# DLRM tower on one core: the dense layer and unit 1's transposes moved in TensorE's order, and one table's last 128 rows fetched singly by SP

## The chip, the cores and the metric

The kernel runs on one core of one Trainium2 chip. The metric is the device time of one execution in microseconds; lower is better. Profiles are of one execution, times in them count from the start of its span.

## The reference

For a batch of 2048, sixteen ids per row choose one row of 16 floats in each of 16 embedding tables (1000 to 125000 rows). An interaction of these 256 numbers with `r_x0` gives `z`, and a small tower follows:

```python
e = jnp.stack([tbl_0[ids[:, 0]], ..., tbl_15[ids[:, 15]]], axis=1)      # 2048 x 16 x 16
A  = jnp.repeat(r_x0, 16, axis=1)                                        # 39 features, each 16 times
Bm = jnp.repeat(e, 39, axis=2).reshape(b, 16 * 39, 16)
z = jnp.einsum('bnh,bnd,nk,khd,kd->bkh', A, Bm, alpha, w, hv[..., 0])
h = jnp.concatenate([z.reshape(b, -1), dense_ctx], axis=1)               # 256 + 16 columns
h = jnp.maximum(h @ W_top1 + b_top1, 0.0)                                # 512
h = jnp.maximum(h @ W_top2 + b_top2, 0.0)                                # 256
y = h @ W_top3                                                           # 1
```

## The kernel before, in words

The batch is cut into eight steps of 256 rows. Steps 0 to 3 are one **unit** each (width 256), steps 4 to 7 are two units each (width 128), so units are 0 to 11 (`UNITS`, L103). Rows are also counted in groups of 128, of which there are 16; the last unit is group 15.

The six small tables are looked up at the start by matrix products: DVE makes one-hot matrices (L507), PE multiplies them with the tables (`lookup`, L564) and ACT keeps the result in `oh_t` (`keep`, L384; its counter is `oh_kept`). The ten large tables (`GATHERED`, L36) are gathered by POOL with one indirect DMA for each table and group (`gather`, L351), 160 in all, in the order of the units. Within units 10 and 11 they come in three chunks (`LAST_GATHERS`, L109: tables 2, 3, 6, 13; then 7, 8, 10, 11, 12; then 14), each with a semaphore of its own.

For a unit `u`, in the order of the data:

- `transpose_e(u)` (L587, matmuls of L596): PE waits for the unit's gathers and turns `e_nat` so that embedding columns lie on partitions; ACT copies the result to `e_t`. Units 10 and 11 do it per chunk (`transpose_chunk`, L600, L606).
- `spread_e(u, c)` for c = 0, 1, 2 (L608, L630): PE spreads `e_t` and `oh_t` over the partitions.
- DVE multiplies the spread values with X (L531), five products ("pieces") for each unit; two for c = 0, two for c = 1, one for c = 2 (two halves in the last unit). `prod` holds four pieces, so DVE's piece n waits for the contraction of piece n - 4.
- `contract(k, u)` for k = 0 to 4 (L633, L645): PE contracts a piece; the five add up in one bank. ACT copies the sum to `z` (`copy_z`, L416).
- `dense_layer(u)` (L650, L663) puts the 16 dense columns' share of the first layer in the banks of `first_layer(0, u)` and `first_layer(1, u)` (L665, L674), which add the share of `z`. `second_layer` (L678, L691) and `third_layer` (L696, L704) follow. ACT applies bias and ReLU between them and stores `y`.

PE executes in the order in which the calls are written: L730 to L740 for unit 0, `unit(u)` at L742 for units 1 to 9, and a list written out for units 10 and 11. There the tower of unit u - 1 is worked in between the steps of unit u. Four scratch banks `sc` go round in the order of `USES` (L131); ACT empties them in the order of `emptied_in` (L139).

SP issues all bulk transfers (L271 on): the indices of the small tables (L309), X (`load_x_nat`, L280), its transposed form to DRAM (`store_x_t`, L286), and from there with a broadcast to SBUF (`load_x`, L291, three for each step), and the weights `w1` and `w2` (L330, L331), which take the place of one-hot matrices and so wait for the last lookup. X is double-buffered by step, so `load_x(c, s)` waits for DVE's products of step s - 2 (L340):

```python
for s in range(2, STEPS):
    sp.wait_ge(x_t_out[s % 2], 16 * X_GROUPS * (s // 2 + 1))
    for c in range(3):
        sp.wait_ge(prod_ready, NPIECE * LAST_UNIT_OF[s - 2] + min(2 * (c + 1), NPIECE))
        load_x(c, s)
    if s + 2 < STEPS:
        store_x_t(s + 2)
        if s + 4 < STEPS:
            load_x_nat(s + 4)
```

## Time and profile before

| | |
|---|---|
| median of 3 runs | 223.7 us (223.62 to 223.75) |
| the profiled execution | 223.08 us, of which the span is 221.2 us |
| PE, weight loads on PE | busy 193.1 us (87%), 141.6 us (64%) |
| DVE, ACT | busy 145.8 us (66%), 54.3 us (25%) |
| POOL | busy 155.0 us (70%), in 160 gathers of 968 ns on average |
| mean granted TensorE clock | 0.977 of full speed |
| DMA | 44.12 MB moved, 199 GB/s on average |

The execution takes about 1.9 us more than its span, which is counted from the first to the last instruction. A busy PE is not a PE at its peak, since ends of matmuls are modelled. An idle engine matters only where another one waits for what it does next, so the busy shares name the candidates and the timelines tell which of them holds a given stretch.

### The profile page before, as it was taken

The page shows a single profiled execution, that of the slowest core. Times are in us where ns is not written, and L with a number is a line of the kernel's source. Part 1 is how long each engine was busy: PE and PEld are TensorE (multiplying, and loading weights), DVE is VectorE, ACT ScalarE, POOL GpSimd, SP SyncE. Part 2 cuts the span into 40 slices and gives each one's busy share as a digit, 9 for nine tenths or more (in the row PEclk, how much of TensorE's full clock was granted, in tenths as well). Part 3 has the DMA queues.
Part 4 walks back from the last instruction along what each step waited for, and adds up shares of the span by engine and source line. Part 5 has one row for each costly group of instructions (what it writes and reads, how often), then busy time and mean ns, then how long its engine had stood idle before and what let it go on. Part 6 is the DMA issues. An engine that isn't in the chain of part 4 may idle for free.

```text
span 221.2 us, 4930 instructions
## 1 busy us (share of the span) xinstructions
PE 193.1 (87%) x2082; PEld 141.6 (64%) x2082; DVE 145.8 (66%) x158; ACT 54.3 (25%) x154; POOL 155.0 (70%) x164
## 2 busy tenths in 40 slices
PE   0098989989569899997999799999999989999986
PEld 0065548844235485784586388878786969779864
DVE  3499999999998916169629909391827365563450
ACT  3200270331310131411131041414141323223214
POOL 4777777777777777777777777777777777777200
PEclk9999999999955999999999999999999999999999
DMA  6769999999987999999589978999915950100000
GB/s 168 212 183 362 375 259 259 283 202 345 352 171 139 246 331 290 192 308 314 117 200 402 191 133 317 216 180 360 217 15 179 303 113 6 12 6 10 6 0 0
DMA packets 36477, 44.12 MB, mean 199 GB/s; under 512 B 26684, under 2 KB 30024, under 8 KB 33224
## 3 DMA queue, kind: packets, MB, share of 16 engines
q1 hardware_dynamic: 30800, 41.36, 64.7%
q0 software_dynamic: 5120, 1.32, 5.8%
q10 hardware_dynamic: 536, 1.13, 1.5%
q8 instruction: 16, 0.26, 0.5%
q14 instruction: 5, 0.04, 0.1%
HBM read 38.52 MB, written 5.28 MB: 198 GB/s over the span
## 4 chain that ended last, share of the span: by engine, by line
POOL 57%; issue 25%; PE 11%; DVE 5%; DMA 2%; ACT 0%; DVEq 0%
POOL e_nat L351 57%; DVE prod L531 5%; PE bank L645 3%; PE bank L691 3%; PE bank L674 2%; PE bank L630 2%; DMA e_nat<-in_tbl_dram,ids 1%; PE bank L663 1%; DMA ids<-in_ids_dram 1%; PE bank L704 1%; PE bank L606 0%; DVEq L154 0%; ACT z L416 0%; ACT y L445 0%
## 5 line engine op out<-in xcount | busy, mean ns | idle before, releaser
L351 POOL DMA_INDIRECT e_nat<-in_tbl_dram,ids x160 | 154.8, 968 | 51.0 <-issue 48.5
L531 DVE TENSOR_TENSOR prod<-x_odd,bank 128x1024 f32<-128x1024 f32 (+2 forms) x31 | 45.6, 1525 | 34.5 <-issue 27.1
L531 DVE TENSOR_TENSOR prod<-x_even,bank 128x1024 f32<-128x1024 f32 (+1 forms) x30 | 45.3, 1571 | 26.0 <-issue 24.6
L645 PE MATMUL bank<-prod,c_all 128*32 128x128 f32 (+1 forms) x960 | 45.3, 321 | 6.0 <-DVE prod L531 5.8
L564 PE MATMUL bank<-late,small_parts 125*64 125x512 bf16 x216 | 35.7, 409 | 13.6 <-DVE late L507 12.5
L645 PEld LDWEIGHTS bank<-prod,c_all 128*32 128x32 f32 x960 | 25.0, 111 | 21.5 <-DVE prod L531 10.3
L507 DVE TENSOR_SCALAR late<-x_odd,const 125x2048 bf16<-125x2048 f16 x54 | 36.4, 744 | 1.8 <-DMA x_odd<-idx 1.4
L564 PEld LDWEIGHTS bank<-late,small_parts 125*64 125x64 bf16 x216 | 19.2, 116 | 25.7 <-issue 13.2
L674 PE MATMUL bank<-z,late 128*128 128x128 f32 (+1 forms) x192 | 32.7, 316 | 1.6 <-ACT z L416 1.2
L674 PEld LDWEIGHTS bank<-z,late 128*128 128x128 f32 x192 | 27.0, 191 | 6.6 <-ACT z L416 5.3
L691 PE MATMUL bank<-h,late 128*128 128x128 f32 (+1 forms) x192 | 30.6, 312 | 0.0
L691 PEld LDWEIGHTS bank<-h,late 128*128 128x128 f32 x192 | 26.9, 191 | 1.9
L630 PE MATMUL bank<-e_t,sel_e 112*128 112x128 f32 (+4 forms) x96 | 24.1, 350 | 0.0
L630 PEld LDWEIGHTS bank<-e_t,sel_e 112*128 112x128 f32 (+2 forms) x96 | 15.5, 200 | 4.3 <-issue 2.5
L416 ACT ACTIVATE z<-bank 128x256 f32<-128x256 f32 (+1 forms) x12 | 5.5, 454 | 51.4 <-PE bank L645 51.4
L630 PE MATMUL bank<-oh_t,sel_o 128*128 128x128 bf16 (+1 forms) x84 | 16.8, 247 | 0.0
L431 ACT ACTIVATE h<-bank,vectors 128x128 f32<-128x128 f32 (+1 forms) x24 | 9.7, 402 | 19.0 <-PE bank L674 19.0
L438 ACT ACTIVATE h<-bank,vectors 128x128 f32<-128x128 f32 (+1 forms) x11 | 4.5, 405 | 32.6 <-PE bank L691 32.6
L384 ACT ACTIVATE oh_t<-bank 128x512 bf16<-128x512 f32 x12 | 6.2, 603 | 22.6 <-PE bank L564 22.5
L481 DVE STREAM_TRANSPOSE x_t<-x_nat 128x512 f32<-128x512 f32 x16 | 10.9, 683 | 0.0
L663 PE MATMUL bank<-dense 16*128 16x128 f32 (+1 forms) x96 | 10.2, 330 | 0.0
L630 PEld LDWEIGHTS bank<-oh_t,sel_o 128*128 128x128 bf16 x84 | 8.2, 101 | 2.6 <-issue 0.6
(40 smaller groups left out, 104.3 us busy)
## 6 DMA issues: line engine op xcount, KB each, us to landing
x_even<-x_by_f SPq DMA_DIRECT2D x12, 1024.0 KB, 8.8
x_odd<-x_by_f SPq DMA_DIRECT2D x12, 1024.0 KB, 9.9
x_by_f<-x_t SPq DMA_DIRECT2D x32, 160.0 KB
x_nat<-in_r_x_dram SPq DMA_DIRECT2D x8, 624.0 KB, 6.4
e_nat<-in_tbl_dram,ids POOLq DMA_INDIRECT x160, 2.3
x_odd<-idx SPq DMA_DIRECT2D x4, 512.0 KB, 7.4
prod<-in_sel_a_dram SPq DMA_DIRECT2D x1, 1280.0 KB, 11.6
x_odd<-idx ACTq DMA_DIRECT2D x2, 512.0 KB, 4.4
```

Source lines behind the costliest of these rows:

```text
L351: nc.gpsimd.indirect_dma_start(e_nat[:, g, n * D:(n + 1) * D], None, T[f"tbl_{t}"], bass.IndirectOffsetOnAxis(ap=ids[:, g, t:t + 1], axis= ...
L384: nc.scalar.activation(oh_t[:, n, g * 512:(g + 1) * 512], LOOKUP_BANK[n][g][:], ACT.Copy).then_inc(oh_kept, 1)
L431: nc.scalar.activation(h1[:, m, 0:wd], src[:, 0:wd], ACT.Relu, bias=b1[:, m:m + 1])
L481: nc.vector.transpose(x_t[u][:, 0:16, :, j], x_nat[u][:, j, 0:4 * P].rearrange("p (c r a) -> p c a r", c=2, a=2)).then_inc(x_turned[u], 1)
L507: nc.vector.tensor_scalar(onehot[n % NOH][0:VP, :], idx[DENSE.index(t)][0:VP, :], vocab_row[0:VP, row:row + 1], None, ALU.is_equal).then_i ...
L531: nc.vector.tensor_tensor(into[:, h:h + rows], x[:, h:h + rows], e, ALU.mult).then_inc(prod_ready, 1)
L564: ins = nc.tensor.matmul(LOOKUP_BANK[pair][g][64 * side:64 * side + 64, :], parts, onehot[n % NOH][0:VP, g * 512:(g + 1) * 512], start=c = ...
L630: ins = nc.tensor.matmul(e_rep[c][:, l * W:l * W + wd], sel, e, start=n == 0, stop=n == len(terms) - 1)
L645: ins = nc.tensor.matmul(zp[32 * q:32 * q + 32, half * W:half * W + wd], c_all[:, k, pair, :], piece[n % NPR][:, pair * wd:(pair + 1) * wd ...
L663: nc.tensor.matmul(dst[g][:, mm * W:mm * W + wd], dense[rows, w_at:w_at + P], dense[rows, b], start=mm == 0, stop=False)
L674: ins = nc.tensor.matmul(sc[k][:, mm * W:mm * W + wd], w1[:, a, cols], z[:, a, 0:wd], start=False, stop=mm == 1 and a == 1)
L691: ins = nc.tensor.matmul(dst[m][:, m * W:m * W + wd], w2[:, c, m * P:(m + 1) * P], h1[:, c, 0:wd], start=c == 0 and (m == 0 or u == LAST), ...
```

## The change

Two things change. First, PE's order. In unit 0 the dense layer comes right behind the spreads, then contractions 1 and 2, and only then unit 1's transposes, which lose their own wait on `oh_kept`; banks go round in the new order. In `unit(u)` (units 1 to 9) the dense layer comes ahead of contraction 3 in place of behind it, and in units of width 256 the third layer of unit u - 1 comes ahead of contraction 4. Second, POOL leaves out the gather of table 2 for group 15 (one of the first four of unit 11), and SP fetches these 128 rows one at a time: it loads the 128 ids into one partition, reads four at a time into registers and issues one DMA of 16 floats for each. The rows are dealt over nine places between SP's other transfers: 8, 8, 12, 16, 16, 16, 16, 20 and 16.

```diff
+FETCHED, FETCHES = (STEPS * SUB - 1, 2), [8, 8, 12, 16, 16, 16, 16, 20, 16]
...
     if u == 0:
-        return [("eT", 0), ("eT", 1), ("a0", 0), ("a1", 0)]
+        return [("eT", 0), ("a0", 0), ("a1", 0), ("eT", 1)]
...
+def third_layer_last(u):
+    return UNITS[u][2] == P
...
-    before = [("y", u - 2)] if 2 <= u <= BY_CHUNK[0] else []
+    before = [("y", u - 2)] if 2 <= u <= BY_CHUNK[0] and third_layer_last(u - 1) else []
...
-        return before + [a0] + ([("eT", u)] if u > 1 else []) + [a1, b]
+        return before + [a0] + ([("eT", u)] if u > 1 else []) + [a1, b] + ([] if third_layer_last(u) else [y])
...
+            def fetch(place):
+                g, t = FETCHED
+                n, first = GATHERED.index(t), sum(FETCHES[:place])
+                for p in range(first, first + FETCHES[place], 4):
+                    _, four = nc.values_load_multi_w_load_instructions(fetch_ids[0:1, p:p + 4], engines=(mybir.EngineType.SP,), min_val=0,
+                                                                       max_val=VOCAB[t] - 1,
+                                                                       skip_runtime_bounds_check_because="the DMA checks its own bounds")
+                    for j, row in enumerate(four):
+                        sp.dma_start(e_nat[p + j:p + j + 1, g, n * D:(n + 1) * D], T[f"tbl_{t}"][bass.ds(row, 1), :]).then_inc(fetched, 16)
...
             sp.dma_start(vectors[:], T["vectors"]).then_inc(vectors_in, 16)
+            g, t = FETCHED
+            sp.dma_start(fetch_ids[:], T["ids"][g * P:g * P + P, t:t + 1].rearrange("p o -> o p"),
+                         allow_slow_non_contiguous=True).then_inc(fetch_ids_in, 16)
+            sp.wait_ge(fetch_ids_in, 16)
+            fetch(0)
...
                 load_x(c, 1)
+            fetch(1)
...
             load_x(2, 1)
+            fetch(2)
...
                     load_x(c, s)
+                fetch(s + 1)
                 if s + 2 < STEPS:
...
-                        gather(SUB * s + at // P, t, gathered_chunk[u][c])
+                        if (SUB * s + at // P, t) != FETCHED:
+                            gather(SUB * s + at // P, t, gathered_chunk[u][c])
...
                 pe.wait_ge(gathered[u], 16 * len(GATHERED) * (wd // P))
-                if u == 1:
-
-                    pe.wait_ge(oh_kept, 4 * (NPAIR - 1) + 1)
...
+                group = SUB * s + at // P
                 for landed in range(c + 1):
-                    pe.wait_ge(gathered_chunk[u][landed], 16 * len(LAST_GATHERS[landed]))
+                    pe.wait_ge(gathered_chunk[u][landed], 16 * sum((group, t) != FETCHED for t in LAST_GATHERS[landed]))
+                    if (group, FETCHED[1]) == FETCHED and FETCHED[1] in LAST_GATHERS[landed]:
+                        pe.wait_ge(fetched, 16 * P)
...
             spread_e(0, 2)
+            dense_layer(0)
+            contract(1, 0)
+            contract(2, 0)
             transpose_e(1)
-            contract(1, 0)
+            contract(3, 0)
             spread_e(1, 0)
-            contract(2, 0)
+            contract(4, 0)
             spread_e(1, 1)
-            contract(3, 0)
-            dense_layer(0)
-            contract(4, 0)
...
-                for k in range(4):
+                for k in range(3):
                     contract(k, u)
                 dense_layer(u)
+                contract(3, u)
+                if not third_layer_last(u):
+                    third_layer(u - 1)
                 contract(4, u)
-                third_layer(u - 1)
+                if third_layer_last(u):
+                    third_layer(u - 1)
```

PE's instructions behind the first contraction and the spreads of unit 0, before (L596 are unit 1's transposes, L645 contractions of eight matmuls each, L630 spreads, L663 the dense layer):

```order
L630 MATMUL bank<-oh_t,sel_o 128x256
L596 MATMUL bank<-const,e_nat 80x128 x2
L596 MATMUL bank<-const,e_nat 112x128 x2
L645 MATMUL bank<-prod,c_all 32x256 x8
L630 MATMUL bank<-e_t,sel_e 128x256
L630 MATMUL bank<-oh_t,sel_o 128x256 x2
L630 MATMUL bank<-e_t,sel_e 128x256
L630 MATMUL bank<-oh_t,sel_o 128x256 x2
L645 MATMUL bank<-prod,c_all 32x256 x8
```

The same place in the changed kernel (L625 transposes, L677 contractions, L662 spreads, L695 dense layer):

```order
L662 MATMUL bank<-oh_t,sel_o 128x256
L695 MATMUL bank<-dense 128x256 x4
L677 MATMUL bank<-prod,c_all 32x256 x16
L625 MATMUL bank<-const,e_nat 80x128 x2
L625 MATMUL bank<-const,e_nat 112x128 x2
L677 MATMUL bank<-prod,c_all 32x256 x8
L662 MATMUL bank<-e_t,sel_e 128x256
L662 MATMUL bank<-oh_t,sel_o 128x256 x2
```

The dense layer and two contractions now stand between the spreads of unit 0 and the transposes of unit 1.

SP's queue in the changed kernel between two parts of X of step 1 (L304) and the weights (L359); the row `TENSOR_LOAD` reads four ids, and each `DMA e_nat` is one fetched row:

```order
L304 DMA x_odd<-x_by_f 128x1x2048 [waits oh_ready1]
L316 TENSOR_LOAD fetch_ids
L320 ISA
L320 DMA e_nat<-in_tbl_dram 1x16
L320 ISA
L320 DMA e_nat<-in_tbl_dram 1x16
L320 ISA
L320 DMA e_nat<-in_tbl_dram 1x16
L320 ISA
L320 DMA e_nat<-in_tbl_dram 1x16
L316 TENSOR_LOAD fetch_ids
```

Before, the weights' load followed the first of these rows directly; now two such groups of four stand between them, and 32 groups in the whole queue.

## Rows read from the trace of the kernel before

**Rows 1.** The page: busy shares, granted clock and DMA in 40 slices
```profile
PEclk9999999999955999999999999999999999999999
DMA  6769999999987999999589978999915950100000
```

**Rows 2.** Timeline of POOL: start us, us, instruction, [idle before]
```profile
55.53 0.94 POOL L351 DMA_INDIRECT e_nat<-in_tbl_dram,ids  x1 [0.30 <-issue]
...
80.52 0.94 POOL L351 DMA_INDIRECT e_nat<-in_tbl_dram,ids  x1 [0.30 <-issue]
...
105.50 0.94 POOL L351 DMA_INDIRECT e_nat<-in_tbl_dram,ids  x1 [0.30 <-issue]
...
155.43 0.94 POOL L351 DMA_INDIRECT e_nat<-in_tbl_dram,ids  x1 [0.30 <-issue]
...
180.41 0.94 POOL L351 DMA_INDIRECT e_nat<-in_tbl_dram,ids  x1 [0.30 <-issue]
...
204.12 0.94 POOL L351 DMA_INDIRECT e_nat<-in_tbl_dram,ids  x1 [0.30 <-issue]
205.37 0.94 POOL L351 DMA_INDIRECT e_nat<-in_tbl_dram,ids  x1 [0.30 <-issue]
```

**Rows 3.** DMA issues of 190 to 206 us: issues, median us to landing
```profile
e_nat<-in_tbl_dram,ids POOLq DMA_INDIRECT x14, 2.3
```

**Rows 4.** Timeline of PE, units 1 to 3, same columns as POOL's
```profile
62.89 1.07 PE L596 MATMUL bank<-const,e_nat 128*80 128x128 f32 x4 [4.54 <-DMA e_nat<-in_tbl_dram,ids]
...
92.27 0.60 PE L596 MATMUL bank<-const,e_nat 128*80 128x128 f32 x4
...
110.81 0.60 PE L596 MATMUL bank<-const,e_nat 128*80 128x128 f32 x4
```

**Rows 5.** Timeline of PE, last units
```profile
162.43 0.41 PE L596 MATMUL bank<-const,e_nat 128*80 128x128 f32 x2 [0.29 <-DMA e_nat<-in_tbl_dram,ids]
...
183.06 0.41 PE L596 MATMUL bank<-const,e_nat 128*80 128x128 f32 x2
...
191.07 0.65 PE L645 MATMUL bank<-prod,c_all 128*32 128x128 f32 x16
...
208.03 0.27 PE L606 MATMUL bank<-const,e_nat 128*112 128x128 f32 x1
...
210.83 0.31 PE L606 MATMUL bank<-const,e_nat 128*80 128x128 f32 x1
...
218.65 0.73 PE L704 MATMUL bank<-h,vectors 128*1 128x128 f32 x4
```

**Rows 6.** Stretches: busy us of each engine, granted clock, DMA share, GB/s
```profile
63.00:72.00 9.00, 9.00 (x48) 4.53 (x49) 7.99 (x11) 0.65 (x2) 6.84 (x8) 0.51 0.72 145
```

**Rows 7.** Timeline of DVE
```profile
57.91 6.68 DVE L531 TENSOR_TENSOR prod<-x_even,bank 128x2048 f32<-128x2048 f32 x3 [0.32 <-PE bank L630]
...
68.79 4.48 DVE L531 TENSOR_TENSOR prod<-x_odd,bank 128x2048 f32<-128x2048 f32 x2 [1.01 <-issue]
...
85.18 2.29 DVE L531 TENSOR_TENSOR prod<-x_odd,bank 128x2048 f32<-128x2048 f32 x1 [7.02 <-PE bank L645]
...
185.19 5.74 DVE L531 TENSOR_TENSOR prod<-x_even,bank 128x1024 f32<-128x1024 f32 x5 [4.49 <-issue]
```

**Rows 8.** Timeline of SP's queue: start us, us in issuing, transfers
```profile
2.71 1.84 SPq L303 DMA_DIRECT2D vectors<-in_vectors_dram  x1
11.94 0.67 SPq L280 DMA_DIRECT2D x_nat<-in_r_x_dram  x1
...
50.06 1.17 SPq L291 DMA_DIRECT2D x_odd<-x_by_f  x2
54.93 0.36 SPq L330 DMA_DIRECT2D late<-in_W_top_z_dram  x1
...
147.19 2.81 SPq L291 DMA_DIRECT2D x_even<-x_by_f  x3
166.99 3.88 SPq L291 DMA_DIRECT2D x_odd<-x_by_f  x3
```

More of the change, by code:

```diff
@@ L99 @@
 assert LAST_OF_PAIR[1] < FIRST_E_AFTER and all(n < NPAIR - 1 for c, n in OH_TERMS if c == 0)
+FETCHED, FETCHES = (STEPS * SUB - 1, 2), [8, 8, 12, 16, 16, 16, 16, 20, 16]
+assert sum(FETCHES) == P and len(FETCHES) == 3 + STEPS - 2
 WHOLE = 4
@@ L186, in interaction_tower @@
         dense = sb("dense", [DENSE_AT[-1] + D, B + N1 // 2])
+        fetch_ids = sb("fetch_ids", [1, P], I32)
         ids = sb("ids", [P, STEPS * SUB, NT], I32)
@@ L244, in interaction_tower @@
         gathered_chunk = {u: [sem(f"gathered{u}_{c}") for c in range(3)] for u in BY_CHUNK}
+        fetched, fetch_ids_in = sem("fetched"), sem("fetch_ids_in")
         dense_in = sem("dense_in")
```

## The prediction

> **What bounds the kernel now.** Start with the page's slices [rows 1]: no engine is saturated, TensorE (PE) runs at full clock but for two slices near 61 to 72 us, and the DMA engines are busy until about 185 us and nearly idle behind that. So the timelines have to say what holds each stretch, and the question at every unit is which comes later: PE arriving at the transposes of that unit's gathered embeddings, or the gathers landing.
>
> GpSimd (POOL) does nothing but gather, and the starts tell its pace [rows 2]. The gather at 55.53 us is the 40th and the one at 205.37 the 160th and last, so one costs (205.37 - 55.53) / 120 = 1.249 us, 0.94 of it busy. It never waits for another engine. Ten gathers feed a half unit and twenty a whole one: unit 1 is complete with the 40th, unit 2 with the 60th (80.52), unit 3 with the 80th (105.50), unit 7 with the 120th (155.43), unit 9 with the 140th (180.41). How long a gather takes to land depends on the other traffic. Where the engines are nearly idle the median is 2.3 us [rows 3]. At unit 1 PE waits 4.54 us and starts at 62.89, which is 7.4 us behind the issue at 55.53 [rows 2, 4]; at unit 7 it starts at 162.43 with a wait of 0.29 us, 7.0 us behind the issue at 155.43 [rows 2, 5].
>
> Now hold PE's starts against that [rows 2, 4, 5]. Unit 2: 92.27, against 80.52 + 2.3 = 82.8 at the earliest; it is late by itself. Unit 3: 110.81 against 107.8. Unit 9: 183.06 against 182.7. The last unit takes its gathers in three chunks, and PE reaches the last two at 208.03 and 210.83. They are complete at 204.12 + 2.3 = 206.4 and 205.37 + 2.3 = 207.7. **From unit 9 to the end nothing waits for POOL**: that stretch is PE work with DVE in its loop, from 183.06 to 219.38, or 36.3 us [rows 5]. Up to unit 9, POOL and PE run neck and neck, with POOL a floor that no reordering of PE moves.
>
> **The change, part by part.**
>
> *One gather fewer on POOL.* The table 2 gather of the last group was among the last ten, so units 0 to 10 get their rows when they did. The last unit's second and third chunks come 1.25 us earlier, 205.2 and 206.5, but PE comes at 208.03 and 210.83. Worth 0 on the path: the cover is PE's own 1.6 us of lateness at the second chunk. If something brought PE forward by more than that, the gather would start to pay.
>
> *The first unit.* Before, transposes for unit 1 stood ahead of pieces 2 to 5 of unit 0's contraction, so PE sat idle for 4.54 us and then ran at half clock: over 63 to 72 us the granted clock is 0.51 [rows 4, 6], that is 1.2 instead of 2.4 GHz. Now the dense layer (some 1.1 us at this unit) and two contractions (1.07 us each at full clock) fill the wait; DVE's third product ends near 57.91 + 6.68/3 = 60.1, so PE works until about 61.2 and idles 1.7 us instead of 4.5. I expect the clock to stay up. DVE is free at 67.8 (it started its next product at 68.79 after 1.01 us of idle time) [rows 7], so the next two pairs end near 76.8. Its fifth product of unit 1 waited 7.02 us for PE, until 85.18. At full clock the chain ahead of it is z, first layer (3.7), second layer (3.6), spread (0.9) and one contraction (1.0), from about 67.5, hence about 77. So PE and DVE gain some 8 us here, and PE reaches unit 2's transposes near 84 instead of 92.27. **It is then held.** The 60th gather lands between 82.8 and 80.52 + 7.4 = 87.9, and unit 3 at 107.8 or later, while PE would come at 86 + 18.5 = 104.5 (18.5 is 110.81 - 92.27, a whole unit). What is left of 8 us at unit 3 is 110.81 less 107.8 to 112.9, that is a gain of 3.0 to a loss of 2.1. At unit 9 the floor is 182.7 against 183.06: **at most 0.36 us is left**. I take 0.3, since there the traffic of the last X transfers is just over.
>
> *The dense part moved ahead of the fourth contraction.* It fills the wait for DVE before that contraction; but the fifth then still waits for DVE. For unit 9, DVE's five products end at 185.19 + 5.74 = 190.93 and the fifth contraction started at 191.07 [rows 5, 7]. Gain 0.1 us. Units before 9 gain the same, and lose it to the floor. In whole units the third layer also slips before the last contraction, where PE waits for DVE anyway: 0.
>
> *SP's 128 fetches.* These are 32 register loads and 128 transfers, plus one for the indices. An issue by SP takes from 0.36 us (one transfer) to 1.17 / 2 = 0.59 us [rows 8]. No row has a register load; it lies between nothing and the shortest round trip, about 2.3 us as a gather lands [rows 3]. So four rows cost 1.4 to 4.7 us, one row 0.36 to 1.2. I take 0.47 for the issue and 0.8 us a load, 0.67 us a row, nearer the low end because a load from SBUF moves 16 bytes; 86 us in all. The Trainium skill (DMA: Bandwidth & Descriptors, Latency and other measured facts) gives a floor of about 600 ns to a tensor load; by it the sum would be 0.62 us a row and 79 us. No row of this profile shows one.
>
> What is queued behind them on SP? At the start SP is free from 2.71 + 1.84 = 4.55 to 11.94 us [rows 8]; the index load takes 0.5 to issue and about 2.3 to land, and 8 rows 5.4, so the loads of X and of the one-hot indices leave about 0.8 us late. Between 50.06 + 1.17 = 51.2 and 54.93 come 8 rows, 5.4 us in a hole of 3.7: the two weight matrices leave 1.7 us late. Both are covered by the 4 us that PE is ahead of the gathers behind unit 2. In the steady part the tightest place is the last one that holds up X: 20 rows, 13.4 us, between the loads of step 6, which have left at 147.19 + 2.81 = 150.0, and those of step 7, which left from 166.99 on [rows 8]. That fits with 3.6 us to spare. Cost on the path 0, if a row stays under 0.85 us.
>
> *Sum.* -0.3 (unit 9's transposes) - 0.1 (its last contraction) + 0 + 0 = **-0.4 us** against the profiled execution of 223.08 us. That execution lies 0.6 us under the median of the runs, 223.7; the same step from the median gives **223.3 us**. A measurement of this kernel can tell about 0.2%, or 0.45 us, from no change, so this forecast is just inside "same".
>
> **Rivals.**
>
> *SP is late and X with it (slower).* If a row costs 0.9 us or more, 16 to 20 rows take 14 to 18 us a step. Two things follow. The loads of step 7 leave after 166.99, so their traffic, which dies out near 182, still runs when unit 9's last gather is issued at 180.41. Then that lands as at unit 7, 7.0 us behind its issue: 187.4 instead of 183.0, up to +4.4 us; 2 us of lateness gives about +2. And at 1.0 us a row the X of each step itself misses its unit by 2 to 5 us. The price is +1.5 to +5, 225.2 to 228.7 us. For it: SP's issues stretch under traffic (3.88 us for three at 166.99, against 0.36 for one [rows 8]). Against: most fetches stand where SP only waits. It decides from 0.85 us a row. Chance 0.22. A rule of the Trainium skill points the same way (DMA: Bandwidth & Descriptors, Why a DMA increments its semaphore by 16 and not by 1): a contiguous row is spread over up to 16 engines, so 64 bytes would become 16 pieces of four bytes and every fetch would touch every queue.
>
> *The clock falls at a later wait (slower).* PE now idles where it did not: up to 4 us at unit 2 and 3 to 6 us at unit 3. The one wait of this length in the trace, 4.54 us, was followed by 9 us at 1.2 GHz [rows 4, 6]. At unit 3 this delays the first spread, thus DVE, by some 3.3 us (seven microseconds of PE work instead of 3.7 between transposes and DVE's start). Unit 4 then starts near 110.2 + 18.5 + 3.3 = 132, and from there to unit 9 PE needs about 52.6 us: 184.6, so +1.5, 225.2 us. For it: the same length of wait. Against: the slack of later units, and a clock that falls at unit 2 is paid from the wait at unit 3. Chance 0.15. The Trainium skill (TensorE: Matmul & The Clock Gate, What's actually happening) has it that the throttled clock is the default and activity lifts it; the trace agrees with 0.51 after that wait.
>
> *The floor is lower than I read it (faster).* If transfers of X leave earlier, because units 4 to 7 start earlier, the landings of units 7 to 9 shorten too, and the tail keeps a little more; with the pace of POOL as it is this gives -0.5 to -1.0, 222.7 to 223.2 us. More than that would need PE ahead at the last unit, where the missing gather would pay up to 1.25. Chance 0.25.
>
> *The fetches displace nothing and the reordering does nothing:* 223.5 to 224.0. It is part of my forecast's case, which has 0.38 in all (222.9 to 224.1 is its own range).
>
> **How the numbers follow.** Faster by over 0.2%: 0.27 (the lower floor, and a bit of the forecast's own case). Within 0.2%: 0.35. Slower: 0.22 + 0.15, with 0.01 of the rest: 0.38. The range starts at 222.8, which leaves out little of the faster case, and runs to 227.0, which leaves out the worst of a late SP.
>
> **What would show it.** At the first unit: no half clock between 61 and 72 us, and DVE's fifth product of unit 1 near 77. At units 2 and 3: PE waiting several microseconds for gathers (if not, the early gain is not there). At unit 9: transposes at 182.7 to 183.1; later by two or more with X traffic still running means SP was late, later with a half clock means the second rival. SP: 0.6 to 0.7 us a row, and the last X loads near 167. In the last unit: no wait for gathers or fetched rows. I am wrong if the stretch from unit 9's transposes to the end is not 36.2 us, or if POOL's pace moves.

## The result: 1.2% slower, and the profile after

The changed kernel takes 226.25 us in the median of 6 runs (225.88 to 227.5), the kernel before 223.8 us beside it; the ratio is 1.0123 with a 95% interval of 1.0094 to 1.0151. The forecast was 223.3 us. Executions of one kernel scatter here by several microseconds (the kernel before from 222.4 to 229 us over the study, and rarely more), so the ratios below leave out the executions that lie more than 1.5% above the fastest of their kernel, which is why a ratio can differ from that of two medians.

The page of the changed kernel, to be held against [rows 1]:

```profile
span 224.1 us, 5348 instructions
...
PE 190.7 (85%) x2082; PEld 140.9 (63%) x2082; DVE 145.4 (65%) x158; ACT 54.8 (24%) x154; POOL 155.6 (69%) x163
...
PEclk9999999999999998599999999999999999999999
DMA  6769999999977999998399779989607930000000
```

The engines' busy times are nearly as before (PE 190.7 against 193.1 us, the others within 0.7), and the span is 2.9 us longer (224.1 against 221.2 us). The half clock of before, near 61 to 72 us, is gone; a new one stands from 88 to 94 us, at the end of a wait of 5.70 us and behind it.

TensorE's transposes of gathered embeddings, units 1 to 3 and 7 to 9 (compare [rows 4, 5]; the bracket is the idle time before them):

```profile
62.37 0.63 PE L625 MATMUL bank<-const,e_nat 128*80 128x128 f32 x4 [0.51 <-DMA e_nat<-in_tbl_dram,ids]
...
90.26 1.07 PE L625 MATMUL bank<-const,e_nat 128*80 128x128 f32 x4 [5.70 <-DMA e_nat<-in_tbl_dram,ids]
...
111.00 0.60 PE L625 MATMUL bank<-const,e_nat 128*80 128x128 f32 x4
...
163.90 0.41 PE L625 MATMUL bank<-const,e_nat 128*80 128x128 f32 x2 [1.84 <-DMA e_nat<-in_tbl_dram,ids]
...
174.29 0.41 PE L625 MATMUL bank<-const,e_nat 128*80 128x128 f32 x2 [0.15 <-DMA e_nat<-in_tbl_dram,ids]
...
185.98 0.41 PE L625 MATMUL bank<-const,e_nat 128*80 128x128 f32 x2 [1.46 <-DMA e_nat<-in_tbl_dram,ids]
```

From unit 9's transposes to the end of the span it is 224.1 - 185.98 = 38.1 us; before it was 221.2 - 183.06 = 38.1 us. **The whole loss lies ahead of unit 9's transposes**, which start 2.92 us later and wait for a gather.

DVE in unit 1, unit 2 and unit 9 (compare [rows 7]):

```profile
68.23 11.04 DVE L563 TENSOR_TENSOR prod<-x_odd,bank 128x2048 f32<-128x2048 f32 x5
...
96.25 11.08 DVE L563 TENSOR_TENSOR prod<-x_even,bank 128x2048 f32<-128x2048 f32 x5 [15.38 <-issue]
...
188.11 5.74 DVE L563 TENSOR_TENSOR prod<-x_even,bank 128x1024 f32<-128x1024 f32 x5 [5.95 <-issue]
```

Its five products of unit 1 run through from 68.23 to 79.27 us without the 7.02 us wait of before. So the early gain is there: PE is ready for unit 2 at 84.6 (90.26 less 5.70 of waiting) where it came at 92.27. It is then given back in one piece, since unit 2's gathers land at 90.2, later than the forecast's latest (87.9), and unit 3 starts at 111.00 against 110.81.

POOL at the 40th and the 140th gather, and SP's queue (compare [rows 2, 8]):

```profile
56.73 0.94 POOL L382 DMA_INDIRECT e_nat<-in_tbl_dram,ids  x1 [0.30 <-issue]
...
181.88 0.94 POOL L382 DMA_INDIRECT e_nat<-in_tbl_dram,ids  x1 [0.30 <-issue]
```

```profile
5.57 0.71 SPq L328 DMA_DIRECT2D fetch_ids<-in_ids_dram  x1
8.78 3.86 SPq L320 DMA_DIRECT2D e_nat<-in_tbl_dram  x8
12.74 0.64 SPq L293 DMA_DIRECT2D x_nat<-in_r_x_dram  x1
...
52.01 4.30 SPq L320 DMA_DIRECT2D e_nat<-in_tbl_dram  x8
56.36 0.37 SPq L359 DMA_DIRECT2D late<-in_W_top_z_dram  x1
...
79.10 8.46 SPq L320 DMA_DIRECT2D e_nat<-in_tbl_dram  x16
...
168.46 3.88 SPq L304 DMA_DIRECT2D x_odd<-x_by_f  x3
173.32 8.66 SPq L320 DMA_DIRECT2D e_nat<-in_tbl_dram  x16
```

SP needs 8.46 / 16 = 0.53 us a row and is not the late one at the loads of X of step 7: its rows before them end at 161.97 (151.11 + 10.86, not shown), and the loads leave at 168.46 because DVE's products of unit 7 are later, by the same 1.47 us as unit 7's transposes. Four rows with no register load among them:

```profile
160.48 1.50 SPq L320 DMA_DIRECT2D e_nat<-in_tbl_dram  x4
```

That is 1.50 / 4 = 0.375 us a row, so the three register loads among the sixteen take (8.46 - 6.0) / 3 = 0.8 us each, with the register work around them.

### The profile page after: what moved, and what is told of

Same layout as the page of the kernel before. It is cut to its first block and busy times, and to the rows that moved or that the text cites. A ratio compares the mean times of both kernels' runs of the same rounds, so it can differ in the third digit from the quotient of the medians.

```text
span 224.1 us, 5348 instructions
## 1 busy us (share of the span) xinstructions
PE 190.7 (85%) x2082; PEld 140.9 (63%) x2082; DVE 145.4 (65%) x158; ACT 54.8 (24%) x154; POOL 155.6 (69%) x163
## 3 DMA queue, kind: packets, MB, share of 16 engines
q1 hardware_dynamic: 31200, 41.37, 63.5%
## 5 line engine op out<-in xcount | busy, mean ns | idle before, releaser
L596 PE MATMUL bank<-late,small_parts 125*64 125x512 bf16 x216 | 35.2, 400 | 14.9 <-DVE late L539 13.6
L677 PE MATMUL bank<-prod,c_all 128*32 128x128 f32 (+1 forms) x960 | 44.0, 313 | 3.8 <-DVE prod L563 3.7
L706 PE MATMUL bank<-z,late 128*128 128x128 f32 (+1 forms) x192 | 34.4, 326 | 3.1 <-ACT z L448 2.7
L677 PEld LDWEIGHTS bank<-prod,c_all 128*32 128x32 f32 x960 | 24.7, 109 | 18.5 <-DVE prod L563 8.8
L596 PEld LDWEIGHTS bank<-late,small_parts 125*64 125x64 bf16 x216 | 18.6, 114 | 27.0 <-issue 14.0
L706 PEld LDWEIGHTS bank<-z,late 128*128 128x128 f32 x192 | 28.1, 197 | 8.2 <-ACT z L448 6.4
L662 PE MATMUL bank<-e_t,sel_e 112*128 112x128 f32 (+4 forms) x96 | 22.6, 334 | 0.0
L662 PEld LDWEIGHTS bank<-e_t,sel_e 112*128 112x128 f32 (+2 forms) x96 | 14.9, 192 | 3.5 <-issue 1.4
L662 PE MATMUL bank<-oh_t,sel_o 128*128 128x128 bf16 (+1 forms) x84 | 16.1, 238 | 0.0
L625 PE MATMUL bank<-const,e_nat 128*80 128x128 f32 (+1 forms) x28 | 5.3, 300 | 9.7 <-DMA e_nat<-in_tbl_dram,ids 9.7
L625 PEld LDWEIGHTS bank<-const,e_nat 128*80 128x80 f32 (+1 forms) x28 | 3.1, 135 | 11.8 <-DMA e_nat<-in_tbl_dram,ids 11.1
(40 smaller groups left out, 114.0 us busy)
```

The costliest lines, as they stand in the source:

```text
L596: ins = nc.tensor.matmul(LOOKUP_BANK[pair][g][64 * side:64 * side + 64, :], parts, onehot[n % NOH][0:VP, g * 512:(g + 1) * 512], start=c = ...
L625: ins = nc.tensor.transpose(dst[0:E_ROWS[w], w * W + j * P:w * W + (j + 1) * P], e_nat[:, SUB * s + at // P + j, E_COL0[w]:E_COL0[w] + E_R ...
L662: ins = nc.tensor.matmul(e_rep[c][:, l * W:l * W + wd], sel, e, start=n == 0, stop=n == len(terms) - 1)
L677: ins = nc.tensor.matmul(zp[32 * q:32 * q + 32, half * W:half * W + wd], c_all[:, k, pair, :], piece[n % NPR][:, pair * wd:(pair + 1) * wd ...
L706: ins = nc.tensor.matmul(sc[k][:, mm * W:mm * W + wd], w1[:, a, cols], z[:, a, 0:wd], start=False, stop=mm == 1 and a == 1)
```

## The experiments

All were compared with the kernel before on the chip on which they ran. Short names are those of the runs. "T9" below is the start of unit 9's transposes on PE, "X7" the issue of the first load of X of step 7.

### The order alone, twice (e1, e9)

SP fetches nothing and POOL gathers all 160:

```diff
-FETCHED, FETCHES = (STEPS * SUB - 1, 2), [8, 8, 12, 16, 16, 16, 16, 20, 16]
+FETCHED, FETCHES = (-1, 2), ...
-            sp.dma_start(fetch_ids[:], ...)
-            sp.wait_ge(fetch_ids_in, 16)
-            fetch(0)
...
-            fetch(1)
...
-            fetch(2)
...
-                fetch(s + 1)
```

> TensorE's new order alone; POOL keeps all 160 gathers and SP fetches nothing. Theory A (the fetches cost the time: they slow POOL's pace early by some 1.5 us and lengthen the landing of unit 9's last gather by another 1.4): POOL's last gather starts near 205.4 us, unit 9's transposes start near 182.7 to 183.1, the time is 223.3 to 223.7 us. Rival B (the new order costs it: PE reaches its units earlier or later and X's transfers of step 7 collide with unit 9's gathers): unit 9's transposes come near 185 and the time is 225 to 226.5 us although POOL keeps its pace.

Measured: ratio 0.9886 (0.9816 to 0.9955), but from three executions only, at 222.3 to 223.2 us, so it was measured once more:

> The new order alone once more, as the yardstick of the three beside it. Theory A: unit 3's last gather lands 3.5 to 5 us and unit 9's 2.4 to 3.2 us behind its issue; most executions 222.3 to 223.5 us, 0.3 to 1% under the kernel before.

Ratio 0.9984 (0.994 to 1.0028), lowest execution 222.69 us. So the new order alone costs nothing and gains at most a little; theory A holds in kind. The transposes of units 3, 7 and 9 in e1:

```profile
109.50 0.64 PE L617 MATMUL bank<-const,e_nat 128*80 128x128 f32 x4 [0.77 <-DMA e_nat<-in_tbl_dram,ids]
...
161.65 0.41 PE L617 MATMUL bank<-const,e_nat 128*80 128x128 f32 x2 [1.06 <-DMA e_nat<-in_tbl_dram,ids]
...
183.26 0.41 PE L617 MATMUL bank<-const,e_nat 128*80 128x128 f32 x2
```

T9 is 183.26 us, and PE arrived just as the rows did (the last landing is recorded at 183.21). The profiled execution of e9 took 226.19 us and shows what the second rival described, at another unit. PE waits 4.24 us at unit 8, and the granted clock behind it is 0.66 over five microseconds (third number from the right; the next one is the busy share of the DMA engines):

```profile
175.01 0.41 PE L617 MATMUL bank<-const,e_nat 128*80 128x128 f32 x2 [4.24 <-DMA e_nat<-in_tbl_dram,ids]
...
186.20 0.38 PE L617 MATMUL bank<-const,e_nat 128*80 128x128 f32 x2
```

```profile
175.00:180.00 5.00, 4.99 (x31) 4.74 (x32) 1.75 (x2) 1.06 (x4) 3.77 (x4) 0.66 0.47 91
```

### The fetches alone (e2)

PE's order as before, POOL and SP as in the changed kernel.

```diff
-        return [("eT", 0), ("a0", 0), ("a1", 0), ("eT", 1)]
+        return [("eT", 0), ("eT", 1), ("a0", 0), ("a1", 0)]
...
-                for k in range(3):
+                for k in range(4):
                     contract(k, u)
                 dense_layer(u)
-                contract(3, u)
...
```

> SP's fetches and POOL's missing gather alone, TensorE in the order of before. Theory A: POOL is late by 1.2 to 1.5 us at its 140th gather, unit 9's transposes come at 185 to 186, the time is 225.5 to 226.5 us. Rival B: the time is that of before within 0.5 us, 223.3 to 224.2.

Ratio 1.0101 (1.0061 to 1.014), median 226.96 us. The fetches bring the loss, the order does not. But POOL's 140th gather was issued at 180.89 us here, half a microsecond late and not 1.2 to 1.5: this part of theory A fell.

```profile
112.66 1.08 PE L628 MATMUL bank<-const,e_nat 128*80 128x128 f32 x4 [6.59 <-DMA e_nat<-in_tbl_dram,ids]
...
188.10 0.38 PE L628 MATMUL bank<-const,e_nat 128*80 128x128 f32 x2
```

In this execution unit 3's rows came at 112.6, PE had waited 6.59 us, and the granted clock was 0.86 from there to unit 4; unit 9 was late by PE's own work.

### The rows in one plain transfer (e3)

POOL's gather is left out as in the change, and the 128 rows come as one transfer of the table's first rows. The rows used are not those of the ids.

```diff
+            sp.dma_start(e_nat[:, g, n * D:(n + 1) * D], T[f"tbl_{t}"][0:P, :]).then_inc(fetched, 16)
...
                     if (group, FETCHED[1]) == FETCHED and FETCHED[1] in LAST_GATHERS[landed]:
-                        pe.wait_ge(fetched, 16 * P)
+                        pe.wait_ge(fetched, 16)
```

> The changed kernel, but the 128 rows come in one plain transfer of the first 128 rows of table 2 instead of by their ids, so this part of the result is not the reference's; no register loads, no single fetches, 159 gathers on POOL. Theory A: as the new order alone, 223.3 to 223.7 us, since the missing gather frees only the last unit, for which PE is late anyway. Rival C (POOL's missing gather pays once the fetches are gone): 1 us or more faster than the new order alone, 222.5 us or less.

Ratio 0.9963 (0.9923 to 1.0002), lowest 222.58 us: as the order alone. The missing gather by itself is worth nothing that can be measured, as forecast, so rival C falls.

### Nothing of the fetches at the start (e4)

```diff
-FETCHED, FETCHES = (STEPS * SUB - 1, 2), [8, 8, 12, 16, 16, 16, 16, 20, 16]
+FETCHED, FETCHES = (STEPS * SUB - 1, 2), [0, 8, 12, 16, 16, 20, 20, 20, 16]
...
             load_dense()
+            sp.dma_start(fetch_ids[:], ...).then_inc(fetch_ids_in, 16)
...
+            sp.wait_ge(fetch_ids_in, 16)
             fetch(1)
```

> The changed kernel with nothing of the fetches in the first 28 us: the id load stands behind the dense loads and the first eight rows go to places 6, 7 and later (0, 8, 12, 16, 16, 20, 20, 20, 16). If the early part of POOL's delay (0.9 us at its 4th gather, 0.5 at its 21st) comes from the fetches and the id load at the start, POOL is late by under 0.6 us at gather 140 and the time falls by 1 to 1.5 us to 224.7 to 225.2. If that delay has another cause (more instructions to bring in, or chance from run to run), the time stays at 225.9 to 226.4.

Ratio 1.0083 (1.0049 to 1.0117), median 226.28 us. POOL's 140th gather is at 180.65 us, in time, and the kernel is as slow as the changed one within the intervals. I had expected 1 to 1.5 us less if POOL was in time. POOL's delay in the changed kernel's profile (1.5 us) was therefore not what makes the change slow.

### The changed kernel again, and the last sixteen rows moved (e5, e6, e7)

e5 is the changed kernel. e6 has no fetch at the last place, e7 holds the last 16 back until unit 9 is under way:

```diff
-FETCHED, FETCHES = (STEPS * SUB - 1, 2), [8, 8, 12, 16, 16, 16, 16, 20, 16]
+FETCHED, FETCHES = (STEPS * SUB - 1, 2), [8, 8, 12, 16, 20, 20, 20, 24, 0]      # e6
```

```diff
                     load_x(c, s)
+                if s == STEPS - 1:
+                    sp.wait_ge(prod_ready, NPIECE * (LAST - 2) + 1)      # e7
                 fetch(s + 1)
```

> The changed kernel once more, on the same chip as the three beside it, as their yardstick. Both theories: 225.9 to 226.5 us, unit 9's last gather lands 4 us or more behind its issue. If POOL's early delay (its 140th gather at 181.9 us instead of 180.4) was a matter of one execution, that gather is at 180.4 to 181.0 here, and the time is nearer 225.

> The changed kernel with the fetches dealt 8, 8, 12, 16, 20, 20, 20, 24, 0: none between the loads of X of step 7 and unit 9's transposes. Theory A (the 16 fetches issued at 173 us stand in the queue behind X together with unit 9's gathers and delay the last of them): its landing falls from 4 to 5 us behind the issue to 2.5 to 3.2, unit 9's transposes come at 183 to 184, the time falls by 1.2 to 2 us against the changed kernel. Rival D (128 fetches cost by their number, wherever they stand): no change within 0.5 us.

> The changed kernel, but SP issues the last 16 fetches only when DVE has made the first product of unit 9, hence after unit 9's transposes. Theory A: as with none at the last place, 1.2 to 2 us under the changed kernel, with the same dealing of the others. Rival D: as the changed kernel. The last rows are issued at 186 to 195 us and needed at 203, so neither theory expects a new wait.

Ratios: e5 1.0098 (1.006 to 1.0137), e6 1.0041 (0.9997 to 1.0085, so 0.4% may be left or nothing), e7 0.9997 (0.9956 to 1.0038). **Moving 16 of 128 rows by fourteen microseconds (e7) takes the loss away**, within intervals of 0.4%, and rival D falls. Unit 9's transposes and SP's last issues, first of e5, then of e7:

```profile
112.13 0.63 PE L625 MATMUL bank<-const,e_nat 128*80 128x128 f32 x4 [3.47 <-DMA e_nat<-in_tbl_dram,ids]
...
132.32 0.38 PE L625 MATMUL bank<-const,e_nat 128*80 128x128 f32 x2
...
186.79 0.41 PE L625 MATMUL bank<-const,e_nat 128*80 128x128 f32 x2 [1.64 <-DMA e_nat<-in_tbl_dram,ids]
```

```profile
169.35 3.88 SPq L304 DMA_DIRECT2D x_odd<-x_by_f  x3
174.22 8.65 SPq L320 DMA_DIRECT2D e_nat<-in_tbl_dram  x16
```

```profile
111.55 0.63 PE L627 MATMUL bank<-const,e_nat 128*80 128x128 f32 x4 [3.14 <-DMA e_nat<-in_tbl_dram,ids]
...
130.06 0.38 PE L627 MATMUL bank<-const,e_nat 128*80 128x128 f32 x2
...
163.47 0.42 PE L627 MATMUL bank<-const,e_nat 128*80 128x128 f32 x2 [0.83 <-DMA e_nat<-in_tbl_dram,ids]
...
184.07 0.41 PE L627 MATMUL bank<-const,e_nat 128*80 128x128 f32 x2 [0.24 <-DMA e_nat<-in_tbl_dram,ids]
```

```profile
168.02 3.88 SPq L304 DMA_DIRECT2D x_odd<-x_by_f  x3
188.11 8.73 SPq L320 DMA_DIRECT2D e_nat<-in_tbl_dram  x16
```

In e5 POOL issued its 140th gather at 180.62 us, as early as before, and T9 is 186.79 all the same: 6.2 us behind it, where it was 2.65 before. So e5 settles that the loss does not need a late POOL.

The two profiles differ by 2.72 us at T9, and the moved rows cannot account for all of it. X7, which leaves ahead of them, differs by 1.33 us already: from unit 3's transposes to unit 4's PE took 20.19 us in e5 at a granted clock of 0.92, and 18.51 us in e7 at 1.00. That is the second rival's half clock, behind a wait of 3.47 us at unit 3. The rest, 1.39 us, is the rows' own.

### Sixteen single fetches and nothing else (e10)

The order alone, one plain transfer for 112 rows, and 16 fetches at the last place only (again not the reference's rows):

```diff
+            sp.dma_start(e_nat[0:rest, g, n * D:(n + 1) * D], T[f"tbl_{t}"][0:rest, :]).then_inc(fetched, 16)
...
-                fetch(s + 1)
+                if s == STEPS - 1:
+                    fetch(s + 1)
```

> The new order, 112 of the 128 rows in one plain transfer of the first rows of table 2 (so that part is not the reference's), and only the last 16 fetched one at a time, at the last place, behind the loads of X of step 7. Theory A: these 16 alone bring most of the delay at unit 9: its last gather lands 4 us or more behind its issue (2.5 to 3.2 without), its transposes come at 184.5 or later, and the time is 1 to 2.5 us over the new order alone, while unit 3's lag stays at 3.5 to 5 us. Rival D (it is the number of fetches, not this place): unit 9's lag stays under 3.3 us and the time within 0.5 us of the new order alone.

Ratio 1.0043 (1.0001 to 1.0085) against 0.9984 for the order alone in the same comparison; lowest execution 223.68 against 222.69 us. The intervals overlap, so the reading rests on the profile:

```profile
109.77 0.63 PE L626 MATMUL bank<-const,e_nat 128*80 128x128 f32 x4 [1.00 <-DMA e_nat<-in_tbl_dram,ids]
...
184.37 0.41 PE L626 MATMUL bank<-const,e_nat 128*80 128x128 f32 x2 [1.78 <-DMA e_nat<-in_tbl_dram,ids]
```

```profile
166.77 3.88 SPq L304 DMA_DIRECT2D x_odd<-x_by_f  x3
171.66 8.44 SPq L320 DMA_DIRECT2D e_nat<-in_tbl_dram  x16
```

Units 3 and 7 are as in e1, X7 is at 166.77 as before, POOL's 140th gather at 180.39, and yet PE waits 1.78 us for the gathers and T9 is 184.37. The DMA engines are all but idle in that stretch, with the fetches (e10, first) and without (e1, second); the column behind the clock is their busy share:

```profile
180.00:182.00 2.00, 1.63 (x25) 1.26 (x26) 0.21 (x1) 0.63 (x2) 1.38 (x3) 1.00 0.10 19
182.00:184.00 2.00, 0.59 (x6) 0.40 (x4) 0.00 (x0) 0.62 (x2) 1.53 (x2) 1.00 0.09 9
```

```profile
180.00:182.00 2.00, 1.60 (x38) 1.02 (x36) 0.94 (x1) 0.29 (x1) 1.39 (x3) 1.00 0.11 13
182.00:184.00 2.00, 1.91 (x16) 1.71 (x16) 0.00 (x0) 1.02 (x5) 1.70 (x2) 1.00 0.13 9
```

A share of 0.10 against 0.11: not bandwidth, but something that the gather's completion has to wait its turn for.

What that is stands in the trace's semaphore events, which no view prints one by one. Each fetched row raises its semaphore twice, some 0.42 us behind its issue and once more when it has landed. In e10 the sixteen rows' packets of 64 bytes ran at 179.36 to 180.83 us, and the packets of the gather issued at 180.39 were through by 182.5. The landings that were still to come, in us (R a row, G one of unit 9's gathers; left out are unit 10's gathers and, before 182.8, landings of unit 9's that came within 0.1 us of one another):

```text
182.48 R  182.67 R  182.85 G  183.04 R  183.22 R  183.41 G  183.59 R  183.78 R  183.96 G  184.14 R  184.33 G
```

They come in single file, 0.18 to 0.19 us apart, and PE starts at 184.37, behind the last G. The changed kernel's profile ends in the same way (unit 10's left out again): 185.00 R, 185.20 R, 185.39 R, 185.57 G, 185.75 R, 185.94 G, and T9 is 185.98. Over the whole of e5, 72 of the 122 gaps between two recorded landings of rows are 0.18 to 0.20 us, 27 are 0.36 to 0.38, and none is shorter than 0.18. Sixteen rows so put 16 x 0.185 = 3.0 us into a line in which some of the gathers' landings stand too.

### One plain transfer at that place (e13)

> The new order, and all 128 rows in one plain transfer of the first rows of table 2 (not the reference's rows), issued at the last place, right behind the loads of X of step 7; no single fetches. If it is the 16 separate transfers that hold unit 9's last gather, this one transfer of 128 rows leaves its lag at 2.4 to 3.3 us and the time with the new order alone. If any small transfer behind X does it, the lag is 3.9 us or more, as with the 16 fetches.

The edit is that of e3, with the transfer behind `load_x` of step 7 (not the reference's rows). Ratio 0.9996 (0.996 to 1.0033); one execution of the twelve took 635.6 us and is left out. In the profiled execution the last landing event of unit 9's gathers is at 182.89 us, 2.25 us behind the issue at 180.64; T9 itself was set by PE (186.31, behind a wait of 2.29 us at unit 8 and a half clock). The landings of this one transfer are not in single file: sixteen of them came between 179.28 and 181.62, some only 0.01 us apart. X7 was early in this execution (165.99), so its landing alone would be weak evidence, 0.6 us ahead of what 17.5 us behind X7 would give; with the ratio and the line of landings in e10 it is enough: one transfer of 128 rows at this place does no harm that can be measured. The separate ones do.

### Fetching where it could pay, and safer places (e8, e11, e12)

e8 and e12 fetch for group 13, so that the missing gather is one that unit 9 waits for; e11 keeps group 15:

```diff
-FETCHED, FETCHES = (STEPS * SUB - 1, 2), [8, 8, 12, 16, 16, 16, 16, 20, 16]
+FETCHED, FETCHES = (STEPS * SUB - 3, 2), [8, 8, 12, 16, 20, 20, 20, 24, 0]      # e8
+FETCHED, FETCHES = (STEPS * SUB - 3, 2), [8, 12, 20, 24, 0, 32, 32, 0, 0]       # e12
+FETCHED, FETCHES = (STEPS * SUB - 1, 2), [8, 12, 16, 16, 0, 24, 24, 0, 28]      # e11, with e7's wait
```

> The fetched rows are those of table 2 for group 13 (unit 9) instead of group 15, dealt 8, 8, 12, 16, 20, 20, 20, 24, 0; POOL's missing gather now is one that unit 9 waits for. Theory A: POOL's last gather for unit 9 is issued 1.25 us earlier, near 179.4, its landing is inside X's traffic of step 7 (over at 180 to 182), so of the 1.25 us some 0.5 to 1.2 arrive: 221.5 to 222.8 us, under the new order alone. Rival E (unit 9 is held by the end of X's traffic and not by POOL): unit 9's transposes stay at 182.7 to 183.3 and the time is that of the new order alone, 222.3 to 223.5.

> The changed kernel with the fetches dealt 8, 12, 16, 16, 0, 24, 24, 0, 28, the last 28 only once DVE has made the first product of unit 9: none stands behind X while units 3, 7 or 9 wait for gathers. Theory A: lags of units 3 and 9 as with the new order alone (3.5 to 5 and 2.4 to 3.2 us), the time within 0.5 us of it, 2.5 to 3.5 us under the changed kernel. Rival D: 224.5 us or more. Rival F (the last unit, freed by POOL's missing gather, has a hidden wait that shows now): under the new order alone by more than 0.5 us.

> Rows of table 2 fetched for group 13 (unit 9), dealt 8, 12, 20, 24, 0, 32, 32, 0, 0. Theory A: unit 9's last gather is issued 1.25 us earlier and nothing of SP's stands in its way, so unit 9's transposes come at 181.5 to 182.5 us and the time is 0.5 to 1.2 us under the new order alone, under both kernels. Rival E (PE itself, or X's traffic, holds unit 9): transposes no earlier than 182.7, no gain against the new order alone. The 32 fetches at the sixth place push X of step 6 to about 160 us; if that is too late, unit 8 starts after 175 and the time rises by a microsecond or more.

Ratios: e8 1.0038 (0.9992 to 1.0084), e11 1.0131 (1.0071 to 1.019), e12 1.0109 (1.004 to 1.0179). All three expectations were wrong. e8 issued unit 9's last gather at 179.95 and it landed at 184.42, but PE itself came at 185.17: it had waited for unit 3's rows until 112.66 and run at a clock of 0.93 behind it, so the earlier gather was never put to the test. e11 was meant to be harmless and is the worst. Its SP queue and PE at unit 3 show why:

```profile
84.07 8.84 SPq L320 DMA_DIRECT2D e_nat<-in_tbl_dram  x16
...
98.69 2.26 SPq L304 DMA_DIRECT2D x_odd<-x_by_f  x3
```

```profile
114.31 1.07 PE L627 MATMUL bank<-const,e_nat 128*80 128x128 f32 x4 [8.65 <-DMA e_nat<-in_tbl_dram,ids]
...
187.94 0.38 PE L627 MATMUL bank<-const,e_nat 128*80 128x128 f32 x2
```

The fetches ahead of it pushed X of step 3 from the 93 us of before to 98.69, so that its traffic ran on top of unit 3's gathers: the 3 MB were through at 114.0 us (107.9 before), and the last gather, issued at 105.93, landed at 114.27. PE waited 8.65 us there, more than in any other run. A place is safe or not by what it pushes behind it as much as by what it stands behind. e12 does the same to X of step 6, which leaves at 167.19 instead of 147.19, as its own expectation had warned.

### Each half of the new order (e14, e15)

Both edits against the kernel before:

```diff
-                for k in range(4):                # e15 has this part of the change alone
+                for k in range(3):
...
-            transpose_e(1)                        # e14 has this part alone
-            contract(1, 0)
+            dense_layer(0)
+            contract(1, 0)
+            contract(2, 0)
+            transpose_e(1)
```

> Only the order of unit 0 is new; the dense part and the third layer stand as before, POOL gathers all, SP fetches nothing. Theory A: unit 2's transposes wait for gathers near 88 us instead of starting at 92, and by unit 3 nothing is left; time within 0.5 us of the kernel before, undisturbed executions 222.7 to 223.7.

> Only the dense part and the third layer are moved within the units; unit 0 is as before. Theory A: 0.1 us for each unit, lost where gathers hold the unit, so within 0.3 us of the kernel before.

e14: 1.001 (0.9969 to 1.005). e15: 0.9973 (0.9936 to 1.0009), lowest 222.78 us. Both are "no change" by their intervals, as expected.

## Why the prediction was wrong

The step that failed is the term for SP's fetches: "Cost on the path 0, if a row stays under 0.85 us." A row took 0.53 us, and the fetches cost 1% all the same.

From T9 to the end of the span it is 38.1 to 38.2 us in every profile of the study but e11's and e12's (39.1; in e11 PE waits another 0.8 us at the last unit, whose fetched rows were issued late, and in e12 unit 9 starts at half clock), so the time is T9 plus a constant, as the forecast had it (its 36.2 us count to the end of the last matmul, and are 36.2 in the changed kernel too). T9 is the later of PE's own arrival and the landing of unit 9's last gather. In the executions in which PE did not come later than that landing, T9 goes with the issue of step 7's X and with what SP queued behind it:

| run | X7 issued, us | T9, us | T9 - X7 |
|---|---|---|---|
| before | 166.99 | 183.06 | 16.1 (2.65 us behind its last gather's issue, near the gather's own floor) |
| e15 | 166.74 | 182.84 | 16.1 (2.4 us behind it, the same) |
| e3 | 168.25 | 184.26 | 16.0 |
| e7 | 168.02 | 184.07 | 16.1 |
| e6 | 169.19 | 185.50 | 16.3 |
| e1 | 166.21 | 183.26 | 17.1 (2.6 us behind its issue: the gather's own floor) |
| after, 16 single fetches behind X | 168.46 | 185.98 | 17.5 |
| e5, the same | 169.35 | 186.79 | 17.4 |
| e4, the same | 168.08 | 185.59 | 17.5 |
| e10, the same | 166.77 | 184.37 | 17.6 |

So the 2.92 us of the two profiles are 1.47 us of a later X7 and 1.45 us of the sixteen fetches behind it (17.52 - 16.07). The first part belongs to that execution: POOL issued unit 7's last gather 1.42 us later (156.85 against 155.43), and it took 7.0 us to land in both. X7 came late without any fetches too, at 168.25 in e3 and 169.45 in e14.

The table is steadier than the rest of the study. In the runs left out PE came after the landing, and there the last gather landed 13.7 to 14.9 us behind X7 without rows behind it (e8, e11, e14) and 15.5 with them (e2), with X7 at 169.5 to 172.3; in e9 and e13, with X7 near 165.5, it landed 2.3 us behind its own issue. So the 1.4 to 1.6 us hold for the executions shown. What carries the account is that they agree with e5 against e7 and e10 against e9 in the ratios (1.0% and 0.6% apart, each give or take 0.6) and with the line of landings.

- **The first unit: right.** The clock stayed up, DVE ran on (its fifth product of unit 1 at 77.0, forecast 77), PE was at unit 2 near 84.6 (forecast 84), and nothing of it was left at unit 3. Unit 2's landing was taken too early (at most 87.9; it was 88.0 to 89.2 in e1, e3 to e10, e13 and e14, and 90.2 in the changed kernel's profile); the half clock behind that longer wait left nothing at unit 3 in the changed kernel (111.00).
- **The missing gather: right,** worth nothing (e3), since POOL does not hold the last unit.
- **The dense part: right in kind.** e15 gives no change within its interval; 0.1 us cannot be told by these runs.
- **SP's fetches: the step that failed.** The text priced a row at 0.67 us, and measured was 0.53. They cost 1% (e2, e5) although SP kept up. I counted them as time of the issuing queue alone. I left out that they also stand in the transfer queues, behind 3 MB of X and beside POOL's gathers, of which the last one counts for the unit: their landings go in single file, 0.185 us each, and hold up the gathers' (e10).
- **The rival "SP is late" named the right place and nearly the right size** (1.5 to 5 us, by unit 9's last gather landing in X's traffic), but with a false condition. Where X7 was late it was not because SP was busy with rows but because PE and DVE were later at units 3 to 7. Part of that goes with the fetches: unit 3's last gather lands 6.0 to 6.7 us behind its issue in e2 and e4 to e8, and 3.5 to 4.6 us in e1, e3, e9, e10 and e13 to e15, with at most 16 single fetches and those far behind. The line of landings is there too: in e5 110.79 G, 110.97 R, 111.16 R, 111.35 R, 111.54 G, 111.91 G, 112.08 G, and PE starts unit 3 at 112.13. The changed kernel's own profile is an exception at unit 3 (landing 3.5 us behind its issue, start at 111.00, by PE): its rows there had landed by 109.53. It had POOL late by 1.5 us instead, which e4 and e5 show to be a matter of that execution.
- **The rule of the Trainium skill beside that rival** (DMA: Bandwidth & Descriptors, Why a DMA increments its semaphore by 16 and not by 1), as I applied it, would have cut each row into 16 pieces. The trace speaks against it: the SP queue has 31200 packets against 30800, and of the 400 new ones 256 belong to the 128 rows, one of 64 bytes and one of four for each (the other 144 load the ids). So a row was not cut up. That the landings follow one another at 0.185 us is shown (e10, e5); that all rows share one DMA engine, which would explain it, is argued, since the profile does not name the engine of a packet.
- **The second rival (a half clock behind a longer wait)** did not act in the changed kernel's own profile, where the half clock stands at unit 2 and nothing of it is left at unit 3. It is real in others: behind unit 3's wait of 2.6 to 8.7 us the stretch to unit 4 took 19.9 to 21.6 us in e2, e3, e5, e8, e11, e12 and e14, at a clock of 0.85 to 0.93, and 18.5 us at 1.00 in the others, also behind waits of 2.8 to 3.1 us (e4, e6, e7); in e9 it acted at unit 8 (T9 186.20). e3 and e14 have it without any single fetch. How much of the median loss is its work, the profiles cannot tell, one for each kernel.

What stays open: why a row's landing takes 0.185 us; how much of the loss comes from the line of landings and how much from a half clock that a later landing brings; and whether the order alone is better than the kernel before (0.9886 and 0.9984 in two comparisons). No version beat both kernels beyond doubt; the order alone is never worse, and is what I would keep.

## What to carry to other kernels

Price a transfer in three places: at the engine that issues it, in the queue that it stands in, and at what else finishes on that queue. A stream of tiny transfers is cheap for an idle engine and can still delay the one completion that everything waits for, as its landings come one by one; put it where nobody is waiting for a landing, and look at what it pushes back. Where two resources run neck and neck, first find the last unit at which the slower one gates the rest, since savings before it are given back and savings behind it in an engine that is not the bound are worth nothing.

## What the runs showed of the hardware

- A register load by SP from SBUF, four words, took 0.51 to 0.75 us by itself (median 0.60, 32 of them in the changed kernel) and about 0.8 us with the register work around it; a single-row transfer took 0.375 us to issue with its own. The Trainium skill (DMA: Bandwidth & Descriptors, Latency and other measured facts) gives some 600 ns as the floor of such a load; the trace's median agrees.
- Sixteen transfers of 64 bytes behind 3 MB on SP's queue made the last of POOL's gathers land 1.4 to 1.6 us later, at a DMA busy share of 0.10 over the two microseconds behind its issue in e10, and of 0.45 and 0.69 at the same place in the changed kernel and in e5.
- Landings of single-row transfers came 0.18 to 0.19 us apart, however fast their packets had run (sixteen packets within 1.5 us in e10).
- A gather that takes 0.94 us to issue landed between 2.3 us and more than 8 us later: in e11 unit 3's was issued at 105.93 and PE started at 114.31.
